# A new hand-written order of TensorE's work in causal attention, with other delays in the planner that orders the other engines

## The chip, the cores and the metric

The kernel runs on one core of one Trainium2 chip. The metric is device time in microseconds (us) of one execution. An interval or a range of runs stands beside each time.

## The reference, cut to what matters

The network has two layers. The input x is 16 batches of 1024 tokens of 256 channels. The first layer's attention part and feed-forward part, the second layer's norm, its q, k, v projections and its feed-forward part are computed in the first 850 us or so, and the change does not touch them. What it touches is the second layer's attention, with 16 heads of 16 channels, a linear position bias and a causal mask:

```python
att = jnp.einsum('bhqd,bhkd->bhqk', q, k) * (1.0 / np.sqrt(HD))
att = att + build_alibi_bias(NH, Tx)[None]
causal = jnp.tril(jnp.ones((Tx, Tx), dtype=bool))
att = jnp.where(causal[None, None], att, -jnp.inf)
att = jax.nn.softmax(att, axis=-1)
y = jnp.einsum('bhqk,bhkd->bhqd', att, v)
y = y.transpose(0, 2, 1, 3).reshape(Bx, Tx, Cx)
return y @ o_w + o_b
```

Here Bx = 16, Tx = 1024, NH = 16, HD = 16. The second layer returns x plus this plus its feed-forward part.

## The kernel before, in words

`prepare` and `project` compute everything up to the operands of the second attention and leave q, k, v, the residual and the feed-forward part in DRAM. `attend` does the attention. It works on 64 groups t: four groups of 4 heads for each of 16 batches. For one group the work is this.

- **keys** and **load** (SyncE's queue): the operands of the maxima pass (`t_qm`, `t_km`) and those of the second pass (`t_q`, `t_k`, `t_v`) come from DRAM into one of three buffer sets, for the group three ahead. The keys go once group t's last maxima are out of TensorE, the load once its last `weigh` is. A load is thirteen transfers of q and k and one of v, in three pieces; keys are two pieces of seven.
- **max** (19 units): TensorE computes scores into one of two slots of PSUM `t_a` (L1571), two matmuls side by side in the array's rows, and VectorE reduces each slot to negated maxima (L1717). With two slots, unit n waits until unit n-2 has been reduced.
- **join**, **split**, **rows**, **lift**, **spread**: VectorE joins the maxima, GpSimd splits them into three bf16 parts, TensorE transposes them into a slot (`rows`, L1583), ScalarE copies them to SBUF (`lift`, L1665) and issues their **write** to DRAM (L1667). Some time later ScalarE waits for that write to have landed and issues the **read** that spreads them over rows of the group's q operand (`spread`, L1673). The first score matmul of the group in the second pass waits for the read.
- **exp** (38 pieces): TensorE computes scores minus maxima into one of three banks of PSUM `t_r` (L1613), and ScalarE exponentiates each bank (L1656). Piece n waits until ScalarE has read piece n-3. GpSimd masks the diagonal tiles (L1794).
- **weigh** (12): TensorE multiplies probabilities by v into `t_y` (L1629), four heads side by side, in fp32. After the fourth and the twelfth a half of the result is turned, divided and turned back by VectorE and GpSimd (L1730, L1734, L1815, L1741), and for every second group split by ScalarE and GpSimd (L1681, L1823).
- **out** (4 for each batch): TensorE projects the result of a batch into a slot (L1596), twelve matmuls each, and VectorE adds the residual (L1747). SyncE stores the batch and then loads the next batch's residual and feed-forward part.

TensorE's order is written out by hand. `CYCLE` lists 74 entries (kind, number, lateness); period p of the program emits each entry once, for group p minus its lateness. A group's work so runs over some four periods, and what counts is each entry's place in the list plus its lateness. The order of the other four engines comes from `plan()`: it walks through TensorE's order with a table of costs and due times in ns, and whenever an engine of the plan is free it takes the ready entry of the lowest rank. Each engine then executes its list in order, waiting on semaphores. So a due time in the planner does not delay anything on the chip by itself. It sets behind which instruction of ScalarE the `spread` stands:

```python
def lifted(t, end):
    pl.issue.append((end, "lift", t, 0))
    pl.give("ACT", end + 8000, t - 0.5, ("spread", t, 0), 330)
...
def spread(t):
    act.wait_ge(s_mw, 16 * (t + 1))
```

The planner gives `lift` 530 ns and adds 110 ns to every end. SyncE's list holds a wait for each `lift` as well, at its planned place between the transfers.

Of the kernel before, what the change touches and what calls it, by code (L numbers as in the profile page):

```python
# [8 lines left out]
ACT = mybir.ActivationFunctionType  # L9
# [1180 lines left out]
def max_units():  # L1190
# [17 lines left out]
A_SLOTS, RING_BANKS, SLOTS = 2, 3, 6  # L1208
BUFS = 3
CYCLE = (  # L1210
    ("max", 6, 12), ("max", 0, 12), ("exp", 29, 14), ("exp", 30, 14), ("weigh", 4, 14), ("exp", 31, 14),
    ("exp", 32, 14), ("exp", 33, 14), ("max", 18, 12), ("max", 13, 12), ("weigh", 5, 14), ("weigh", 6, 14),
    ("exp", 34, 14), ("exp", 35, 14), ("max", 11, 11), ("max", 15, 11), ("exp", 36, 14), ("exp", 37, 14),
    ("weigh", 7, 14), ("max", 12, 11), ("exp", 0, 13), ("exp", 1, 13), ("exp", 2, 13), ("max", 10, 11),
    ("weigh", 8, 14), ("rows", 0, 12), ("exp", 3, 13), ("exp", 4, 13), ("exp", 5, 13), ("max", 4, 11),
    ("max", 14, 11), ("weigh", 9, 14), ("exp", 6, 13), ("exp", 7, 13), ("max", 2, 11), ("exp", 8, 13),
    ("exp", 9, 13), ("exp", 10, 13), ("max", 9, 11), ("weigh", 10, 14), ("exp", 11, 13), ("exp", 12, 13),
    ("max", 5, 11), ("weigh", 11, 14), ("exp", 13, 13), ("exp", 14, 13), ("exp", 15, 13), ("max", 1, 11),
    ("max", 8, 11), ("exp", 16, 13), ("exp", 17, 13), ("weigh", 0, 13), ("out", 0, 14), ("out", 2, 15),
    ("out", 1, 14), ("exp", 18, 13), ("exp", 19, 13), ("exp", 20, 13), ("max", 16, 11), ("max", 7, 11),  # L1220
    ("exp", 21, 13), ("exp", 22, 13), ("weigh", 1, 13), ("max", 17, 11), ("exp", 23, 13), ("exp", 24, 13),
    ("exp", 25, 13), ("out", 3, 15), ("max", 3, 11), ("weigh", 2, 13), ("weigh", 3, 13), ("exp", 26, 13),
    ("exp", 27, 13), ("exp", 28, 13),
)
OUTS = 4

# [59 lines left out]
def plan():  # L1286


    pl = Planner()
# [7 lines left out]

    def lifted(t, end):
        pl.issue.append((end, "lift", t, 0))
        pl.give("ACT", end + 8000, t - 0.5, ("spread", t, 0), 330)  # L1300

    def weighted(t, c, end):
        def scaled(end):
# [20 lines left out]
    def possible(kind, t, x):  # L1324
        ready = 0.0
        if kind in ("max", "rows", "out") and len(slot_freed) >= A_SLOTS:
            ready = pl.when(*slot_freed[-A_SLOTS])
        if kind == "exp" and len(ring_freed) >= RING_BANKS:
            ready = pl.when(*ring_freed[-RING_BANKS])
        if kind == "max" and t > 1:  # L1330
            ready = max(ready, pl.when("join", t - 2, 0))
        if kind == "rows":
            ready = max(ready, pl.when("split", t, 0))
        if kind == "exp":
            r = PIECES[x][0]
            if x == 0:
                ready = max(ready, pl.when("spread", t, 0) + 4500)
            n = NQ * t + r - SLOTS
            if n >= 0 and x == FIRST_PIECE[r]:
                ready = max(ready, pl.when("weighed", n // NQ, n % NQ) - 250)  # L1340
        if kind == "weigh":
            ready = max(ready, pl.when("masked", t, x))
            if KEY_QUADS[x][0] == 0 and t + KEY_QUADS[x][1] > 0:
                ready = max(ready, pl.when("swap", t, 0) if KEY_QUADS[x][1] else pl.when("swap", t - 1, 1))
        if kind == "out":
            ready = max(ready, max(pl.when("ylow", NG * t + n, 2 * x // OUTS) for n in (1, 3)))
            ready = max(ready, pl.when("shift", t, 2 * x + 1))
        return ready + pl.HOP

    now, layout = 0.0, "exp"  # L1350
    for rank, kind, t, x in cyclic():
        pl.settle(now)
        while possible(kind, t, x) > now:
            soon = min([max(e[0], pl.free[n]) + 1 for n, todo in pl.todo.items() for e in todo] or [pl.FAR])
            now = max(now + 1, min(possible(kind, t, x), soon))
            pl.settle(now)
# [11 lines left out]
        elif kind == "rows":  # L1368
            now += 80
            slot_freed.append(("lift", t, 0))  # L1370
            pl.give("ACT", now + 165, rank, ("lift", t, 0), 530, lambda end, t=t: lifted(t, end))
        elif kind == "exp":
            r, h0 = PIECES[x]
# [538 lines left out]
```

## Time and profile before

| | us |
|---|---|
| median of 3 runs (2586.49 to 2591.39) | 2587.26 |
| the profiled execution: its own time | 2587.26 |
| the profiled execution: span from first to last instruction | 2585.5 |

The span is cut in the page into 40 slices of some 65 us. The first 13 and part of the 14th are the two layers up to the second attention; `attend` begins at some 877 us. A window's row has each engine's busy time with its count of instructions behind it, then the share of full speed at which TensorE's clock was granted, the mean busy share of the 16 DMA engines (a little over 1 when all are full) and GB/s. A matmul's end is modelled in this profile, so that busy TensorE does not by itself say that it is never held up: the distance from one row's start to the next row's start does.

### The profile page before, as it was taken

How to read it: one execution, taken by the hardware profiler on the slowest of the kernel's cores; microseconds unless marked ns; L12 is line 12 of the kernel's file. 1: busy time of each engine (PE TensorE's matmuls, PEld its weight loads, DVE VectorE, ACT ScalarE, POOL GpSimd, SP SyncE). 2: the span in 40 equal slices, each digit the busy share in tenths (PEclk: the TensorE clock that was granted, in tenths of full speed). 3: DMA queues.
4: the chain of work that ended last, by engine and by line, in shares of the span. 5: the costliest groups of instructions: out<-in, count | busy, mean ns of one | idle time of the engine just before them, and what ended most of it. 6: DMA issues, size and time to landing. Idle time of an engine off the chain costs nothing.

```text
span 2585.5 us, 56476 instructions
## 1 busy us (share of the span) xinstructions
PE 2471.9 (96%) x21670; PEld 1412.7 (55%) x21670; DVE 2179.0 (84%) x3022; ACT 1852.1 (72%) x3375; POOL 1123.0 (43%) x1436
## 2 busy tenths in 40 slices
PE   6769989999999689999999999999999999999998
PEld 4559988999999433444444434444444344444443
DVE  3458878888888789999999999998999999989992
ACT  2248768888887358777777787777777877777776
POOL 3335545555555215344344353443443534434434
PEclk9889999999999779999999999999999999999999
DMA  2015565555554677858777778597777786877762
GB/s 77 1 37 165 177 168 177 176 179 176 177 174 157 169 118 142 158 101 165 144 118 148 122 146 160 100 166 142 120 148 115 151 162 99 162 146 121 148 90 67
DMA packets 355167, 353.46 MB, mean 137 GB/s; under 512 B 112024, under 2 KB 280366, under 8 KB 354496
## 3 DMA queue, kind: packets, MB, share of 16 engines
q1 hardware_dynamic: 345794, 346.33, 61.8%
q10 hardware_dynamic: 9104, 3.51, 0.8%
q8 instruction: 172, 2.82, 0.5%
q14 instruction: 97, 0.79, 0.1%
HBM read 228.62 MB, written 120.06 MB: 135 GB/s over the span
## 4 chain that ended last, share of the span: by engine, by line
PE 63%; DVE 2%; ACT 1%; issue 0%; POOLq 0%; POOL 0%; ACTq 0%; DVEq 0%
PE t_r L1613 24%; PE t_y L1629 22%; PE t_a L1571 13%; PE t_a L1596 4%; DVE t_mxc L1717 2%; ACT t_prob L1656 1%; PE t_a L1583 0%; DVE t_ysw L1730 0%; POOLq L1410 0%; DVE t_o L1747 0%; POOL t_yn L1815 0%; DVE t_yT L1741 0%; ACT t_yh L1681 0%; DVE t_rec L1734 0%; ACTq L1673 0%
## 5 line engine op out<-in xcount | busy, mean ns | idle before, releaser
L1656 ACT ACTIVATE t_prob<-t_r 128x512 f32<-128x512 f32 (+1 forms) x2432 | 1217.9, 579 | 359.7 <-PE t_r L1613 342.7
L1717 DVE TENSOR_REDUCE t_mxc<-t_a 128x2 f32<-128x1024 f32 (+3 forms) x1216 | 1348.6, 1154 | 92.3 <-PE t_a L1571 92.2
L1613 PE MATMUL t_r<-t_q,t_k 109*128 109x128 bf16 (+4 forms) x4608 | 699.2, 277 | 2.5 <-ACT t_prob L1656 0.6
L1629 PE MATMUL t_y<-t_prob,t_v 128*32 128x512 f32 (+3 forms) x6144 | 628.1, 496 | 0.0
L1613 PEld LDWEIGHTS t_r<-t_q,t_k 102*128 102x128 bf16 (+1 forms) x4608 | 315.3, 98 | 440.7 <-ACT t_prob L1656 278.8
L1571 PE MATMUL t_a<-t_km,t_qm 63*128 63x128 bf16 (+4 forms) x4608 | 410.7, 279 | 28.6 <-DVE t_mxc L1717 19.6
L1794 POOL TENSOR_SCALAR_AFFINE_SELECT t_prob<-t_prob 128x512 f32<-128x512 f32 x512 | 316.6, 634 | 243.9 <-ACT t_prob L1656 235.2
L1571 PEld LDWEIGHTS t_a<-t_km,t_qm 51*128 51x128 bf16 (+1 forms) x4608 | 154.6, 95 | 302.2 <-DVE t_mxc L1717 189.2
L1815 POOL TENSOR_TENSOR t_yn<-t_ysw,t_rec 128x256 f32<-128x256 f32 x128 | 79.4, 620 | 531.3 <-DVE t_rec L1734 531.3
L1629 PEld LDWEIGHTS t_y<-t_prob,t_v 128*32 128x32 f32 x6144 | 134.5, 108 | 183.7 <-issue 114.9
L1168 POOL TENSOR_TENSOR j_part<-p_rest,j_part 128x1024 bf16<-128x1024 f32 x64 | 138.1, 2158 | 143.4 <-ACT j_part L985 143.4
L909 PE MATMUL j_b<-j_x1s,p_w_hi 128*128 128x512 f32 x512 | 160.6, 395 | 1.7 <-DVE j_ffn L1124 1.7
L1138 POOL TENSOR_TENSOR j_rstd<-j_ve,j_neghalf 128x4 f32<-128x4 f32 x64 | 92.8, 1451 | 130.0 <-DVE j_ve L1049 130.0
L1823 POOL TENSOR_TENSOR t_yl<-t_yT,t_yh 128x512 fp32r<-128x512 f32 x64 | 81.4, 1272 | 102.1 <-ACT t_yh L1681 102.1
L1730 DVE STREAM_TRANSPOSE t_ysw<-t_y 128x512 f32<-128x512 f32 x128 | 90.2, 705 | 40.1 <-PE t_y L1629 40.1
L991 ACT CAST j_mixs<-p_mix 128x1024 fp32r<-128x1024 f32 x64 | 67.4, 1054 | 59.0 <-DVE p_mix L1057 59.0
L902 PE MATMUL j_b<-p_w_hi,j_x1s 128*128 128x256 f32 x512 | 95.7, 282 | 10.8 <-DVE p_rest L1071 10.8
L909 PEld LDWEIGHTS j_b<-j_x1s,p_w_hi 128*128 128x128 f32 x512 | 94.3, 189 | 21.0 <-issue 1.9
L902 PE MATMUL j_b<-p_w_hi,j_xT 128*128 128x256 f32 x512 | 99.7, 288 | 2.5 <-DVE j_xT L1052 2.5
L909 PE MATMUL j_b<-j_x1s,p_w_lo 128*128 128x512 f32 x256 | 100.7, 393 | 0.0
L902 PE MATMUL j_b<-p_w_hi,j_mixs 128*128 128x256 f32 x512 | 98.1, 286 | 0.0
L902 PE MATMUL j_b<-p_w_hi,j_ksq 128*128 128x256 f32 x512 | 96.8, 284 | 0.0
(203 smaller groups left out, 3626.0 us busy)
## 6 DMA issues: line engine op xcount, KB each, us to landing
t_q<-scr_q SPq DMA_DIRECT2D x384, 128.0 KB
t_k<-scr_k SPq DMA_DIRECT2D x384, 128.0 KB
scr_q<-j_part SPq DMA_DIRECT2D x96, 256.0 KB, 3.4
scr_k<-j_part SPq DMA_DIRECT2D x96, 256.0 KB, 2.6
t_qm<-scr_q SPq DMA_DIRECT2D x384, 64.0 KB
t_km<-scr_k SPq DMA_DIRECT2D x384, 64.0 KB
scr_v<-j_v SPq DMA_DIRECT2D x32, 544.0 KB, 5.0
t_v<-scr_v SPq DMA_DIRECT2D x64, 272.0 KB
```

The lines of the kernel that those rows point to most:

```text
L902: mm = pe.matmul(bk[:, t * D:(t + 1) * D], src[x][:, k, t * P:(t + 1) * P], weight[y][:, k, :], start=(n == 0), stop=(n == len(TERMS) - 1))
L909: mm = pe.matmul(bk[:, c * MS:(c + 1) * MS], weight[y][:, k, c * P:(c + 1) * P], src[x][:, k, :], start=(n == 0), stop=(n == len(TERMS) - 1))
L1138: pool.tensor_tensor(rstd[:, z, :], ve[:, z, :], neghalf[:, :], ALU.pow).then_inc(s_rs[z], 1)
L1168: pool.tensor_tensor(part[:, slot_of(n, m), 2, :, :], rest[:, n, :, :], part[:, slot_of(n, m), 1, :, :], ALU.subtract).then_inc(s_lo[n], 1)
L1571: mm = pe.matmul(abank[n % A_SLOTS][:, 512 * e + at + lo:512 * e + at + hi], q_max[t % BUFS][64 * e:64 * e + depth, h, i * P:(i + 1) * P], ...
L1596: mm = pe.matmul(abank[n % A_SLOTS][:, two * D:(two + 1) * D], y[:, f, q0:q0 + P], w[:, f, :], start=(k == 0), stop=(k == len(terms) - 1))
L1613: mm = pe.matmul(ring[n % RING_BANKS][:, s * w + lo:s * w + hi], k_op[z][0:deep, h0 + s, j * P:(j + 1) * P], q_op[z][0:deep, h0 + s, q0 + ...
L1629: mm = pe.matmul(ybank[32 * h:32 * h + 32, q0 - 512 * c:q0 - 512 * c + w], v[t % BUFS][:, j, h * VW:h * VW + 32], prob[:, (NQ * t + r) % S ...
L1656: nc.scalar.activation(prob[:, q % SLOTS, h0:h0 + m, 0:w], ring[n % RING_BANKS][:, 0:m * w].rearrange("p (h n) -> p h n", h=m), ACT.Exp).t ...
L1717: V.tensor_reduce(out, data, AX.X, ALU.max, negate=True).then_inc(s_au, 1)
L1730: V.transpose(ysw[:, c, :, :].rearrange("p b d -> p (b d)"), ybank[:, :]).then_inc(s_y, 1)
L1794: pool.affine_select(piece, piece, [[0, GH], [1, P]], ALU.is_ge, zero, base=0, channel_multiplier=-1).then_inc(s_mask, 1)
```

## The change

The list `CYCLE` is replaced by another order of the same 74 entries, with other latenesses (3 to 8 in place of 11 to 15; a number common to all of them has no effect). And the planner has two other due times: the `spread` is due 4000 ns after the end of the `lift` in place of 8000, and the first `exp` piece of a group 4000 ns after the `spread` in place of 4500.

```diff
 CYCLE = (
-    ("max", 6, 12), ("max", 0, 12), ("exp", 29, 14), ("exp", 30, 14), ("weigh", 4, 14), ("exp", 31, 14),
-    ("exp", 32, 14), ("exp", 33, 14), ("max", 18, 12), ("max", 13, 12), ("weigh", 5, 14), ("weigh", 6, 14),
-    ("exp", 34, 14), ("exp", 35, 14), ("max", 11, 11), ("max", 15, 11), ("exp", 36, 14), ("exp", 37, 14),
-    ("weigh", 7, 14), ("max", 12, 11), ("exp", 0, 13), ("exp", 1, 13), ("exp", 2, 13), ("max", 10, 11),
-    ("weigh", 8, 14), ("rows", 0, 12), ("exp", 3, 13), ("exp", 4, 13), ("exp", 5, 13), ("max", 4, 11),
-    ("max", 14, 11), ("weigh", 9, 14), ("exp", 6, 13), ("exp", 7, 13), ("max", 2, 11), ("exp", 8, 13),
-    ("exp", 9, 13), ("exp", 10, 13), ("max", 9, 11), ("weigh", 10, 14), ("exp", 11, 13), ("exp", 12, 13),
-    ("max", 5, 11), ("weigh", 11, 14), ("exp", 13, 13), ("exp", 14, 13), ("exp", 15, 13), ("max", 1, 11),
-    ("max", 8, 11), ("exp", 16, 13), ("exp", 17, 13), ("weigh", 0, 13), ("out", 0, 14), ("out", 2, 15),
-    ("out", 1, 14), ("exp", 18, 13), ("exp", 19, 13), ("exp", 20, 13), ("max", 16, 11), ("max", 7, 11),
-    ("exp", 21, 13), ("exp", 22, 13), ("weigh", 1, 13), ("max", 17, 11), ("exp", 23, 13), ("exp", 24, 13),
-    ("exp", 25, 13), ("out", 3, 15), ("max", 3, 11), ("weigh", 2, 13), ("weigh", 3, 13), ("exp", 26, 13),
-    ("exp", 27, 13), ("exp", 28, 13),
+    ("weigh", 1, 6), ("exp", 19, 6), ("exp", 20, 6), ("max", 8, 4), ("exp", 21, 6), ("out", 0, 7), ("out", 2, 8),
+    ("out", 3, 8), ("exp", 22, 6), ("max", 17, 4), ("exp", 23, 6), ("exp", 24, 6), ("max", 6, 4), ("exp", 25, 6),
+    ("weigh", 2, 6), ("weigh", 3, 6), ("exp", 26, 6), ("exp", 27, 6), ("max", 18, 4), ("max", 0, 4),
+    ("exp", 28, 6), ("exp", 29, 6), ("exp", 30, 6), ("weigh", 4, 6), ("exp", 31, 6), ("exp", 32, 6),
+    ("exp", 33, 6), ("max", 15, 4), ("max", 14, 4), ("exp", 34, 6), ("exp", 35, 6), ("weigh", 5, 6),
+    ("weigh", 6, 6), ("max", 12, 3), ("max", 13, 3), ("exp", 36, 6), ("exp", 37, 6), ("exp", 0, 5),
+    ("weigh", 7, 6), ("max", 11, 3), ("exp", 1, 5), ("exp", 2, 5), ("exp", 3, 5), ("max", 2, 3), ("weigh", 8, 6),
+    ("max", 9, 3), ("exp", 4, 5), ("exp", 5, 5), ("out", 1, 7), ("exp", 6, 5), ("max", 10, 3), ("weigh", 9, 6),
+    ("max", 4, 3), ("exp", 7, 5), ("exp", 8, 5), ("exp", 9, 5), ("max", 16, 3), ("exp", 10, 5), ("weigh", 10, 6),
+    ("weigh", 11, 6), ("exp", 11, 5), ("exp", 12, 5), ("max", 7, 3), ("max", 1, 3), ("exp", 13, 5),
+    ("exp", 14, 5), ("exp", 15, 5), ("weigh", 0, 5), ("rows", 0, 4), ("exp", 16, 5), ("exp", 17, 5),
+    ("exp", 18, 5), ("max", 3, 3), ("max", 5, 3),
 )
...
     def lifted(t, end):
         pl.issue.append((end, "lift", t, 0))
-        pl.give("ACT", end + 8000, t - 0.5, ("spread", t, 0), 330)
+        pl.give("ACT", end + 4000, t - 0.5, ("spread", t, 0), 330)
...
             if x == 0:
-                ready = max(ready, pl.when("spread", t, 0) + 4500)
+                ready = max(ready, pl.when("spread", t, 0) + 4000)
```

## Rows read from the trace of the kernel before

**Rows 1.** The page: TensorE's granted clock in 40 slices.

```profile
PEclk9889999999999779999999999999999999999999
```

**Rows 2.** Windows of two groups: length; PE, PEld, DVE, ACT, POOL; clock; DMA share.

```profile
1500.40:1524.90 24.50, 24.50 (x242) 9.47 (x241) 23.00 (x26) 19.80 (x41) 15.16 (x21) 1.00 0.68 114
...
1549.20:1576.50 27.30, 27.30 (x267) 12.26 (x265) 24.51 (x28) 19.92 (x41) 8.32 (x15) 1.00 0.62 102
```

**Rows 3.** Timeline of TensorE: start, length, what, how many.

```profile
1504.55 0.85 PE L1629 MATMUL t_y<-t_prob,t_v 128*32 128x384 f32 x8
1505.34 0.39 PE L1571 MATMUL t_a<-t_km,t_qm 51*128 51x384 bf16 x4
1505.66 0.99 PE L1613 MATMUL t_r<-t_q,t_k 102*128 102x512 bf16 x3
1506.58 0.34 PE L1571 MATMUL t_a<-t_km,t_qm 51*128 51x256 bf16 x4
...
1518.56 0.26 PE L1583 MATMUL t_a<-t_identb,t_mpart 128*96 128x128 bf16 x1
1518.65 0.73 PE L1613 MATMUL t_r<-t_q,t_k 109*128 109x128 bf16 x6
...
1525.62 0.61 PE L1613 MATMUL t_r<-t_q,t_k 102*128 102x512 bf16 x2
1526.17 1.06 PE L1629 MATMUL t_y<-t_prob,t_v 128*32 128x512 f32 x8
1527.16 0.82 PE L1613 MATMUL t_r<-t_q,t_k 102*128 102x512 bf16 x3
1527.92 0.61 PE L1571 MATMUL t_a<-t_km,t_qm 51*128 51x512 bf16 x6
1528.46 0.66 PE L1613 MATMUL t_r<-t_q,t_k 102*128 102x512 bf16 x2
```

**Rows 4.** Timeline of ScalarE: the maxima's copy, write and read.

```profile
1543.47 0.31 ACTq L1667 DMA_DIRECT2D scr_m<-t_mrows  x1
...
1550.66 0.24 ACTq L1673 DMA_DIRECT2D t_q<-scr_m  x1
```

**Rows 5.** The same view, one group earlier.

```profile
1518.85 0.26 ACT L1665 COPY t_mrows<-t_a 96x128 bf16<-96x128 bf16 x1 [0.31 <-PE t_a L1583]
1519.14 0.31 ACTq L1667 DMA_DIRECT2D scr_m<-t_mrows  x1
...
1527.65 0.24 ACTq L1673 DMA_DIRECT2D t_q<-scr_m  x1
```

**Rows 6.** Timeline of SyncE's queue: a load in the steady state.

```profile
1524.45 0.26 SPq L85 DMA_DIRECT2D t_q<-in_q_pos  x1
...
1530.44 0.42 SPq L93 DMA_DIRECT2D t_v<-scr_v  x1
```

**Rows 7.** Windows: the DMA engines' share during one load and two writes.

```profile
924.00:930.00 6.00, 6.00 (x41) 2.93 (x41) 4.97 (x5) 4.32 (x11) 2.50 (x4) 0.50 1.10 145
1494.60:1502.40 7.80, 7.80 (x90) 3.15 (x88) 7.21 (x10) 7.10 (x16) 2.49 (x4) 1.00 0.99 261
1519.10:1520.60 1.50, 1.50 (x18) 0.44 (x17) 0.91 (x3) 1.11 (x4) 1.05 (x2) 1.00 0.39 100
...
1527.00:1538.00 11.00, 11.00 (x109) 4.03 (x106) 10.62 (x12) 8.71 (x18) 5.20 (x6) 1.00 1.12 153
```

**Rows 8.** L1667, write of 924.0 us: its row and its landing.

```profile
L1667 ACTq DMA_DIRECT2D scr_m<-t_mrows x1: 354/354/354, 924.0 to 924.0; - x1
...
DMA to landing us min/median/max: 6.5/6.5/6.5
```

**Rows 9.** L1667, all 64 writes: landing times.

```profile
DMA to landing us min/median/max: 1.4/3.2/7.8
```

**Rows 10.** Timeline of SyncE's queue before that write, at the stage's start.

```profile
920.69 0.48 SPq L85 DMA_DIRECT2D t_q<-in_q_pos  x1
```

**Rows 11.** Groups by line, 877 to 921 us, before the first `exp`.

```profile
L1717 DVE TENSOR_REDUCE t_mxc<-t_a 128x2 f32<-128x1024 f32 (+3 forms) x40 | 43.5, 1162 | 0.7 <-PE t_a L1571 0.6
```

## The prediction

> **What bounds the kernel now.** I read the page's clock line first, then the windows of single groups, the timeline of TensorE inside them, the waits' queue partner (ScalarE), and last the writes and the DMA engines. The clock is at nine tenths of full speed or more from slice 16 to the end, and lower at the start of the attention stage (the two 7s) [rows 1]. Three busy columns matter in a group's window [rows 2]: without projections it lasts 24.5 us, in which VectorE works 23.0, ScalarE 19.8 and TensorE all the time. Two projections make it 27.3, 2.8 more; two of each kind make a batch of some 104 us. VectorE gains only 1.5 of those 2.8, so it isn't what fills a group. Does TensorE really stream? Starts tell [rows 3]: three whole `exp` pieces and the change to the next kind take 0.76 us (1527.16 to 1527.92), two 0.55, a whole `weigh` 0.99, one of 384 columns 0.79, a `max` alone 0.32, two together 0.54. So a `max` is 0.22 and a change of kind 0.10. One row stands out: 1505.66 to 1506.58 is 0.92 where 0.76 is due. I put everything that TensorE waits in a group at 0.35 us, an estimate: that 0.16 and as much again for places of some 0.05. TensorE is the bound, with no slack to pay for a new wait.
>
> **The change, by parts.** *The order.* Both lists hold the same work. Counted in the lists, kinds change 38 times a group before and 39 times after: 0.10 x 64 = +6 us. Nothing else of TensorE's own work differs. What can be won is the 0.35 us of waits, 22 us in 64 groups; by the spacing of pieces I see no reason that more or less is waited (runs of two or three `exp` between `max` and `weigh` in both), and take 0, with 22 us to either side as bounds. The group's overlap is the same too: by place and lateness the first `max` stands 2.08 periods ahead of the group's `exp` 0 before and 2.05 after, the last `weigh` 1.31 and 1.30 behind it. The projections are a pair and two singles a batch in both: 0.
>
> *The maxima's way through DRAM.* This is what moves. `rows` stood 0.93 periods ahead of its group's `exp` 0 and now stands 0.58 ahead, 14.2 us of 24.4. More important is what it meets. Before, `rows` stood 0.24 periods ahead of `weigh` 11, which frees the load. The load runs from 1524.45 [rows 6], 5.3 us after the write was issued at 1519.14 [rows 5]: the write goes out just ahead of it, with the DMA engines' share at 0.39 [rows 7]. Now `rows` follows `weigh` 11: between them stand `exp` 11, 12, `max` 7, 1, `exp` 13, 14, 15 and `weigh` 0. By the rows that is 0.39 (`weigh` 11 has 128 columns, and 128 fewer cost 0.20) + 0.55 + 0.54 + 0.76 + 0.99 = 3.2 us; the load is issued when that `weigh` is done, some 0.5 us after it begins, the write 0.58 us after `rows` begins (1518.56 to 1519.14 [rows 3, 5]). So the write leaves 3.2 + 0.6 - 0.5 = 3.3 us into every load. From about 2.5 to 13.5 us of a load the DMA engines are full, share 1.12 [rows 7].
>
> The trace has one write at that very place, in the first groups: load from 920.69 [rows 10], write at 924.0, 3.3 us in, share 1.10 [rows 7]. It landed after 6.5 us [rows 8]. Over all 64 writes landing takes 1.4, median 3.2, at most 7.8 [rows 9]; the 7.8 is the write of 1494.6, at a share of 0.99 [rows 7], when a batch's residual is loaded. I take 6.5, with 3.2 and 7.8 as bounds.
>
> The Trainium skill ("DMA: Bandwidth & Descriptors", "Queues, rings and completion order") says that an engine of the DMA serves the queues in turn, packet by packet, so that ScalarE's write would not stand behind SyncE's backlog; the same page ("Anatomy of one DMA") gives some 2.0 us as the fixed cost of a transfer. By that the wait computed below is 0 and the sum ends 88 us lower. The trace agrees only at a low share.
>
> *ScalarE meets the write too early.* The planner's due time sets where `spread` stands among the pieces. At 8000 ns it was issued 8.5 us after the write (1519.14 to 1527.65 [rows 5]) or 7.2 (1543.47 to 1550.66 [rows 4]), one piece apart. The slowest write took 7.8 and stood in a group of the longer distance. At 4000 it comes 4.5 us after the write, or up to 1.3 us earlier. With the write at 6.5 ScalarE stands for 2.0 us or more, once in each group. Behind it in ScalarE's queue stand the next `exp` pieces. Behind those wait TensorE, three pieces on, and GpSimd's masks.
>
> What the three banks hide, in a group without projections, counted from the start of `rows`: 0.09 for itself, `exp` 16 to 18 0.76, `max` 3, 5 0.43 (they are narrower), `weigh` 1 0.79, `exp` 19, 20 0.55, `max` 8 0.32, `exp` 21, 22 0.55, `max` 17 0.32, `exp` 23, 24 0.55, `max` 6 0.27, `exp` 25 0.31, `weigh` 2, 3 0.8, `exp` 26, 27 0.55, `max` 18, 0 0.54, so `exp` 28 is due at 6.8. TensorE is through piece 24 at 4.3; ScalarE begins some 0.4 us behind it, takes 0.52 a piece (19.8 us for 38 [rows 2]) and ends it at some 5.2, where it meets the spread. The write lands at 0.58 + 6.5 = 7.1, issuing the read takes 0.24 [rows 4], piece 25 is read from 7.4 to 7.9. `exp` 28 starts 1.1 us late, and as pieces then follow at ScalarE's 0.52 us and not at 0.22, `exp` 30 is 1.65 late. I take 1.6. When one projection (1.4 us of TensorE, half of the 2.8) stands behind `exp` 21, the spread is met after piece 21, some 3.8, and `exp` 25 waits for piece 22: 2.0 late. With two projections there `exp` 22 itself is only due at 5.9: 0.6 late. A batch loses 1.6 + 1.6 + 2.0 + 0.6 = 5.8 us. The last three groups have no load beside them, so 61 groups or 15.25 batches: **+88 us**. With a landing of 7.1 it is 125, with 5.5 it is 33, below 4.5 it is 0. Nothing takes it back, since TensorE has no slack.
>
> *The read.* It is issued 7.4 us after `rows`, and `exp` 0 is due at 14.2, itself late by 1.6. The rows give no landing for the read; the write's largest, 7.8, stands for it: 15.2 against 15.8, hidden. *SyncE's queue* now has its wait for `lift` in the middle of a load. Its issuing takes 6.4 us (1524.45 to 1530.87) and `lift` is done at 3.3: 0, and only the 272 KB of v is behind it. *The start.* Before the first `exp` VectorE reduces maxima at 1.16 us each while TensorE has half a clock [rows 11]. The first `rows` moves from behind 23 of these units to behind 29, and the first `exp` from 41 to 40. The write comes 7 us later, lands in at most 7.8, and the read follows: up to 3 us late, I take +1. *The end*: 0, lateness is alike.
>
> **Sum.** The profiled execution's own time is 2587.3, which is also the median. 2587.3 + 6 + 88 + 1 = 2682 us, +3.7%.
>
> **Rivals.** *A, the forecast*: a wait of ScalarE for the write in nearly all groups, TensorE late by 1 to 2 us each: 2630 to 2740 us.
> *B, the write lands within 4.5 us anyway*, because a steady load leaves it its turns: for it, half of all writes take 3.2 us or less [rows 9]; against it, those went out with the engines at a low share, and the one that met a load took 6.5 [rows 8]. Then +6 +1 and up to 22 us of waits either way: 2570 to 2616. Its lower half is the side faster than before: with the 0.35 us of waits gone from each group 2587 - 22 + 7 = 2572. It decides if the landing stays under 4.5 us.
> *C, VectorE's slots.* From `max` 11 to `max` 16 the new list has six units with 6.2 us of TensorE between first and last; five reductions at 1.16 us and, if it falls there, a turn of `t_y` (some 1 us, an estimate: a smaller pass than a reduction) make 6.8. With two slots 1.2 us of that is covered, and VectorE is not behind at that place unless the stretch before it was as dense. If it is, 0.6 us a group: 2587 + 7 + 38 = 2632, without A.
> *D, the clock*: TensorE's waits of 2 us in 26 could draw the granted clock down, as between 877 and 921 us, where it had half of the time to wait [rows 1, 11]. At a share of 0.95 over the stage's 1650 us it adds 85 us to A: some 2770. Against it: in those stretches TensorE was free for half of the time, here for a fifteenth.
>
> **How the numbers follow.** Chances: A 0.58, B 0.30, C 0.09, D 0.03. A difference under 0.2%, 5 us, can't be told from none in this kernel. Of B I give 0.13 to faster, 0.09 to the same and 0.08 to slower, since the extra change of kind pulls up and the waits may go either way. That makes faster 0.13, same 0.09, slower 0.78. The range reaches from inside B, 2577, to 2740, landing near 7.3 us in all groups; what is outside is some 0.08 below and 0.10 above. A's own range is 2630 to 2740.
>
> **What the profile after would show.** The landing of L1667 with a median near 6.5 us (in B under 4.5); L1673 issued at the moment the write lands, 6 to 7 us after L1667, and not 4.5; ScalarE's longest idle stretch in each group ahead of the piece behind it, and starts of L1613 behind `weigh` 3 and `max` 0 off by 1 to 2 us; a group near 26 us where it was 24.5, VectorE's busy time unchanged at 23.0. C would show in waits of L1571 for L1717. I am wrong if the write lands quickly inside a load, if ScalarE's list has the spread behind more pieces than 4.5 us' worth, or if the new order saves more of TensorE's waits than I found to be there.

## The result, and the profile after

The changed kernel takes **2679.25 us** (median of 4 runs, 2675.48 to 2687.61); the kernel before takes 2587.9 us (4 runs, 2586.49 to 2591.39). The ratio is 1.0356, with a 95% interval of 1.033 to 1.0384: slower by 3.6%. The profiled execution of the changed kernel took 2693.73 us by itself, with a span of 2691.1; it is the longest of this kernel's runs on record, 14 us above the median, and what is read from its trace holds for it.

The page after: the granted clock by slices, against [rows 1], and the chain of work that ended last. From slice 15 on the clock's digits are nines here as before, so what the clock does in single groups has to be read from windows.

```profile
PEclk9889989999999599999999999999999999999999
...
PE t_y L1628 19%; PE t_r L1612 19%; DMA scr_m<-t_mrows 11%; PE t_a L1570 10%; PE t_a L1595 2%; ACT t_prob L1655 2%; DVE t_mxc L1716 2%; ACT t_mrows L1664 0%; PE t_a L1582 0%; ACTq L1672 0%; POOLq L1409 0%; ACT t_yh L1680 0%; DVE t_ysw L1729 0%; DVE t_o L1746 0%; POOL t_yn L1814 0%
```

(Lines of `attend` are one lower than before.) A DMA stands in the chain with 11% of the span: the write of the maxima. The chain before, by engine, has no DMA:

```profile
PE 63%; DVE 2%; ACT 1%; issue 0%; POOLq 0%; POOL 0%; ACTq 0%; DVEq 0%
```

The view of that write's line answers to [rows 9], and says who waited for it:

```profile
L1666 ACTq DMA_DIRECT2D scr_m<-t_mrows x64: 310/375/376, 910.8 to 2640.4; - x64
...
  ACT t_prob L1655: 87.0, 37
...
DMA to landing us min/median/max: 1.4/5.9/9.2
```

The median landing went from 3.2 to 5.9 us, and ScalarE idles 87.0 us for it, in 37 stretches that the view can name. TensorE's waits for ScalarE, ahead of the score pieces, were all but zero before (the last two numbers of the page's row: idle 2.5 us in all, 0.6 of it for ScalarE), and are 61.1 us after:

```profile
L1613 PE MATMUL t_r<-t_q,t_k 109*128 109x128 bf16 (+4 forms) x4608 | 699.2, 277 | 2.5 <-ACT t_prob L1656 0.6
...
PE t_r L1612 <- ACT t_prob L1655: 61.1, 72, 3.2
```

Windows of three neighbouring groups, `rows` to `rows`, answer to [rows 2]. The first has two projections, the other two have none:

```profile
1513.00:1540.30 27.30, 27.30 (x267) 12.31 (x265) 24.76 (x28) 19.83 (x40) 8.29 (x15) 1.00 0.96 215
1540.30:1570.20 29.90, 27.50 (x243) 10.28 (x241) 23.93 (x25) 19.65 (x40) 16.16 (x22) 0.89 0.47 94
1570.20:1595.70 25.50, 24.89 (x243) 9.42 (x241) 23.45 (x26) 19.52 (x40) 10.34 (x17) 1.00 0.67 110
```

The group of two projections is as long as before, to 0.1 us. The others are longer by 1 to 5 us, with busy times of VectorE and ScalarE within 1 us of those before. The second row holds two losses at once. Here is its start in the timelines of ScalarE, then of TensorE:

```profile
1540.30 0.38 ACTq L1666 DMA_DIRECT2D scr_m<-t_mrows  x1
1540.72 1.09 ACT L1655 ACTIVATE t_prob<-t_r 128x512 f32<-128x512 f32 x2 [0.45 <-PE t_r L1612]
1541.69 0.62 ACT L1680 CAST t_yh<-t_yT 128x512 fp32r<-128x512 f32 x1
1542.19 3.06 ACT L1655 ACTIVATE t_prob<-t_r 128x512 f32<-128x512 f32 x6
1547.63 0.24 ACTq L1672 DMA_DIRECT2D t_q<-scr_m  x1
1547.92 2.07 ACT L1655 ACTIVATE t_prob<-t_r 128x512 f32<-128x512 f32 x4 [2.67 <-DMA scr_m<-t_mrows]
```

```profile
1545.24 0.86 PE L1628 MATMUL t_y<-t_prob,t_v 128*32 128x256 f32 x16
1546.03 0.39 PE L1612 MATMUL t_r<-t_q,t_k 102*128 102x512 bf16 x1
1548.57 0.61 PE L1612 MATMUL t_r<-t_q,t_k 109*128 109x128 bf16 x2 [2.15 <-ACT t_prob L1655]
...
1551.47 1.94 PE L1628 MATMUL t_y<-t_prob,t_v 128*32 128x512 f32 x8
1553.34 1.14 PE L1612 MATMUL t_r<-t_q,t_k 109*128 109x128 bf16 x6
...
1558.78 1.06 PE L1628 MATMUL t_y<-t_prob,t_v 128*32 128x512 f32 x8
1559.78 0.39 PE L1570 MATMUL t_a<-t_km,t_qm 51*128 51x512 bf16 x2
```

The write leaves at 1540.30 and lands 7.3 us later. ScalarE is through its pieces at 1545.25, stands 2.4 us at the spread, and issues the read the moment the write has landed. TensorE runs on for what the banks hold, then stands 2.15 us. That is the wait. Then the second loss: the whole `weigh` behind it takes 1.87 us from start to start (1551.47 to 1553.34), against 1.00 at 1558.78 and 0.99 before [rows 3]. The granted clock was 0.89 in this window, which makes some 6.6 us at half, 1.2 GHz (2 x 0.11 x 29.9). The trace's clock records have the one stretch at half from 1547.9 us on, so it began inside the idle stretch.

### The profile page after: what moved, and what is told of

It reads as the page before. It is cut to its first block, busy times and chain, and to the rows that moved or that the text cites. A ratio compares the mean times of both kernels' runs of the same rounds, so it can differ in the third digit from the quotient of the medians.

```text
span 2691.1 us, 56476 instructions
## 1 busy us (share of the span) xinstructions
PE 2511.4 (93%) x21670; PEld 1421.7 (53%) x21670; DVE 2209.8 (82%) x3022; ACT 1842.1 (68%) x3375; POOL 1124.2 (42%) x1436
## 4 chain that ended last, share of the span: by engine, by line
PE 51%; DMA 11%; ACT 3%; DVE 2%; issue 1%; ACTq 0%; POOLq 0%; POOL 0%; DVEq 0%
PE t_y L1628 19%; PE t_r L1612 19%; DMA scr_m<-t_mrows 11%; PE t_a L1570 10%; PE t_a L1595 2%; ACT t_prob L1655 2%; DVE t_mxc L1716 2%; ACT t_mrows L1664 0%; PE t_a L1582 0%; ACTq L1672 0%; POOLq L1409 0%; ACT t_yh L1680 0%; DVE t_ysw L1729 0%; DVE t_o L1746 0%; POOL t_yn L1814 0%
## 5 line engine op out<-in xcount | busy, mean ns | idle before, releaser
L1612 PE MATMUL t_r<-t_q,t_k 109*128 109x128 bf16 (+4 forms) x4608 | 736.8, 280 | 68.9 <-ACT t_prob L1655 61.1
L1570 PE MATMUL t_a<-t_km,t_qm 63*128 63x128 bf16 (+4 forms) x4608 | 424.8, 281 | 28.4 <-DVE t_mxc L1716 19.5
L1628 PEld LDWEIGHTS t_y<-t_prob,t_v 128*32 128x32 f32 x6144 | 141.7, 109 | 166.1 <-issue 111.7
```

The lines of the kernel that those rows point to most:

```text
L1570: mm = pe.matmul(abank[n % A_SLOTS][:, 512 * e + at + lo:512 * e + at + hi], q_max[t % BUFS][64 * e:64 * e + depth, h, i * P:(i + 1) * P], ...
L1612: mm = pe.matmul(ring[n % RING_BANKS][:, s * w + lo:s * w + hi], k_op[z][0:deep, h0 + s, j * P:(j + 1) * P], q_op[z][0:deep, h0 + s, q0 + ...
L1628: mm = pe.matmul(ybank[32 * h:32 * h + 32, q0 - 512 * c:q0 - 512 * c + w], v[t % BUFS][:, j, h * VW:h * VW + 32], prob[:, (NQ * t + r) % S ...
```

## The experiments

Eight kernels were run, in two sets, each set beside runs of the kernel before on its own chip (2591.65 us in the first, 2589.69 in the second). The ratios below are against those.

**1. The new order, the old due times.**

```diff
-        pl.give("ACT", end + 4000, t - 0.5, ("spread", t, 0), 330)
+        pl.give("ACT", end + 8000, t - 0.5, ("spread", t, 0), 330)
...
-                ready = max(ready, pl.when("spread", t, 0) + 4000)
+                ready = max(ready, pl.when("spread", t, 0) + 4500)
```

> The new order of TensorE kept, both due times of the planner back at 8000 and 4500 ns, so that ScalarE meets the spread some 8.4 us after the write instead of 4.5. My theory (ScalarE meets the write before it has landed): the write still takes about 6 us, ScalarE no longer waits for it, and the time falls from 2679 to 2590 to 2610 us; up to some 1 us a group may come back as a wait of TensorE for the read, since it is issued 3 us later and the first exp piece stands 14.2 us behind rows (then up to 2650). Rival, the order itself (VectorE's slots, other waits) costs the time: it stays at 2660 to 2690 us.

Measured: 2603.79 us (2602.32 to 2604.99), ratio 1.0048 (1.0033 to 1.0063). The lists of TensorE, VectorE and SyncE are those of the changed kernel; `spread` stands behind 11 to 16 pieces instead of 6 to 9. The landing is as slow as in the changed kernel, and no wait for it is left in the view of waits:

```profile
DMA to landing us min/median/max: 1.4/6.0/9.2
```

So of some 91 us, 75 to 80 go with the place of the spread. TensorE waits for a read once, 0.2 us.

**2. The old order, the new due times.**

```diff
-        pl.give("ACT", end + 8000, t - 0.5, ("spread", t, 0), 330)
+        pl.give("ACT", end + 4000, t - 0.5, ("spread", t, 0), 330)
...
-                ready = max(ready, pl.when("spread", t, 0) + 4500)
+                ready = max(ready, pl.when("spread", t, 0) + 4000)
```

> The old order kept, only the two due times as in the changed kernel (4000 and 4000 ns). TensorE's and SyncE's lists are those of before. My theory: the write goes out ahead of the load and lands within 3.6 us in three groups of four, no wait there; in the fourth it meets the residual's load and takes 7.2 us, ScalarE waits 2.5 us, TensorE is 1.5 to 2.3 us late, 16 times: 2612 to 2625 us. Rival, the due times alone make the loss: 2650 to 2680. Rival, the order alone: 2588, no change.

Measured: 2663.89 us (2659.7 to 2667.84), ratio 1.028 (1.0263 to 1.0296). Where the waits come was right, how much they cost was far too low. The view of waits has them in 16 groups, one a batch:

```profile
ACT t_prob L1656 <- DMA scr_m<-t_mrows: 39.3, 16, 2.8
```

But each batch lost 4.5 us (72 us in 16), not 1.5 to 2.3. By its time alone the run lies in the range of the rival "the due times alone make the loss". And it has the price right: the old order with the new due times costs 72 us, the new order with the old ones 12, both together 91. So the shorter due times cost nearly as much without the new order as with it. What my theory has right is the place: by the starts of `rows`, the group whose write meets the residual's load went from 24.5 to 28.7 us, and the other three groups of a batch are within 0.3 us of their lengths before. The timeline of TensorE in one of these groups shows what I had left out:

```profile
1417.39 0.60 PE L1613 MATMUL t_r<-t_q,t_k 102*128 102x512 bf16 x2
1417.92 0.34 PE L1571 MATMUL t_a<-t_km,t_qm 51*128 51x256 bf16 x4
1418.19 0.43 PE L1629 MATMUL t_y<-t_prob,t_v 128*32 128x128 f32 x8
1418.55 0.60 PE L1613 MATMUL t_r<-t_q,t_k 102*128 102x512 bf16 x2
1421.65 0.39 PE L1613 MATMUL t_r<-t_q,t_k 102*128 102x512 bf16 x1 [2.50 <-ACT t_prob L1656]
1421.97 0.63 PE L1571 MATMUL t_a<-t_km,t_qm 51*128 51x128 bf16 x12
1422.53 0.93 PE L1613 MATMUL t_r<-t_q,t_k 102*128 102x512 bf16 x2
1423.39 1.94 PE L1629 MATMUL t_y<-t_prob,t_v 128*32 128x512 f32 x8
1425.26 1.21 PE L1613 MATMUL t_r<-t_q,t_k 102*128 102x512 bf16 x3
1426.41 0.61 PE L1571 MATMUL t_a<-t_km,t_qm 51*128 51x512 bf16 x6
```

TensorE idles 2.50 us, and the window 1422.7 to 1426.1 has a granted clock of 0.50:

```profile
1422.70:1426.10 3.40, 3.40 (x13) 0.51 (x12) 2.67 (x3) 1.65 (x4) 0.00 (x0) 0.50 1.07 180
```

In it the same list of instructions takes 0.86 instead of 0.55, 1.87 instead of 0.99, 1.15 instead of 0.76 [rows 3]: 1.6 us lost. Added to the wait of 2.5 that is 4.1 of the 4.5 us. A us at half clock costs 0.46 us here (1.58 / 3.4). That price is from this one stretch; where it is used below, the result is an estimate.

**3. The changed kernel, the load issued behind the write.** SyncE's list alone differs.

```diff
-                pl.issue += [(now + 3000 * z, "load", t, z) for z in range(LOAD_PIECES)]
+                pl.issue += [(now + 7500 + 2500 * z, "load", t, z) for z in range(LOAD_PIECES)]
```

> The changed kernel with SyncE's list alone altered: a group's load is issued behind the wait for lift, not ahead of it; lists of all other engines, the two due times of 4000 among them, are the same. My theory: the write no longer meets full DMA engines, its median landing falls from 5.9 us to 2 to 4 us, ScalarE's wait goes in most groups, and the time falls to 2590 to 2615 us. Rival, the write is slow for a reason other than the load, or the wait is not what costs: 2665 to 2690 us.

Measured: 2630.34 us (2615.97 to 2637.6), ratio 1.0144 (1.011 to 1.0178), some 50 us less than the changed kernel, and some 15 more than the upper end of what I expected. The write's landing in its line's view, and ScalarE's wait for it in the view of waits:

```profile
DMA to landing us min/median/max: 1.4/2.8/9.1
```

```profile
ACT t_prob L1655 <- DMA scr_m<-t_mrows: 12.4, 9, 3.9
```

Nothing but the load's place has changed, and the landing is halved: it was the load that made the write slow. Of the nine waits left, one is the first groups' (3.9 us); the other eight are in the groups where a batch's residual was loaded just before (issued 12 us ahead of the write, with keys behind it; the write lands after 4.4 to 6.5 us there and after at most 3.7 in the others): the same trouble with another transfer. The profiled execution (span 2614.2) is the quickest of the four. Its TensorE waits 13.3 us for ScalarE, which is most of what separates it from experiment 1 (span 2601.1, 3.1 us of such waits). Why the other three take 13 to 22 us more than it is not shown: they have no trace, only clocks of 0.972 to 0.974 against 0.975.

**4. The changed kernel, the spread due at 2000 ns.**

```diff
-        pl.give("ACT", end + 4000, t - 0.5, ("spread", t, 0), 330)
+        pl.give("ACT", end + 2000, t - 0.5, ("spread", t, 0), 330)
```

> The changed kernel with the spread due 2000 ns after the lift instead of 4000: ScalarE meets it some 2 us earlier, and waits some 2 us longer for the same landing. My theory: those 2 us go over to TensorE one for one in the 61 groups with a load, +90 to +125 us, to 2770 to 2805 us; more if the granted clock falls further. Rival, the banks hide most of such a wait or the order is the cause: within 20 us of 2679.

Measured: 2847.38 us (2836.54 to 2851.68), ratio 1.0984 (1.0951 to 1.1017), +168 us against the changed kernel, 42 us above the upper end of what I expected of the waits. The wait and the time at half clock both grow. Mean granted clock and ScalarE's and TensorE's waits:

```profile
core 0: 2842.2 us, clock 0.938
```

```profile
ACT t_prob L1655 <- DMA scr_m<-t_mrows: 195.5, 55, 6.4
...
PE t_r L1612 <- ACT t_prob L1655: 159.8, 87, 6.5
```

TensorE's waits rise from 61.1 to 159.8 us, +99. The clock of 0.938 over 2842.2 us is 352 us at half, against 183 us in the changed kernel's profiled execution (2 x 0.034 x 2691.1); at 0.46 that is +78 us. Together 177. Span against span, which is what these two traces can be held to, 151 were measured (median against median 168), so the sum is too high by 26 and one of its terms or their overlap is not right. That the clock is a third to a half of the loss is an estimate.

**5. The old order, the spread due at 5000 ns**, to tell the wait from the clock.

```diff
-        pl.give("ACT", end + 8000, t - 0.5, ("spread", t, 0), 330)
+        pl.give("ACT", end + 5000, t - 0.5, ("spread", t, 0), 330)
```

> The old order of TensorE, the spread due 5000 ns after the lift (the first exp piece 4500 after the spread, as before). With 4000 a batch lost 4.3 us in its one group with a late write (7.1 to 7.3 us): 2.5 us of waiting, then a stretch of 3.4 to 6.8 us in which the clock was granted at half. Here the spread stands one piece further down (10 pieces behind lift instead of 9), and ScalarE waits 2.0 us or less. Theory 1 (wait plus clock, the clock falls only behind a long enough idle stretch): most of those stretches at half vanish and the loss of a batch falls to 1.5 to 2.5 us: 2612 to 2635 us. Theory 2 (the wait alone, one for one): 0.5 us less a batch: 2650 to 2660 us.

Measured: 2628.33 us (2626.76 to 2630.91), ratio 1.0152 (1.0138 to 1.0165). The batch's loss went from 4.5 to 2.4 us for one piece, 0.52 us, of delay. TensorE's waits fell from 40.8 to 23.0 us:

```profile
core 0: 2625.0 us, clock 0.970
```

```profile
PE t_r L1613 <- ACT t_prob L1656: 23.0, 17, 1.9
```

The clock rose from 0.965 to 0.970, from 186 to 158 us at half: 28 us, worth 13. With 18 from the waits that is 31 of the 33 us between the two spans. Theory 1 has the right size, but the stretches at half did not mostly vanish: about half of them did. How often an idle stretch of 1.9 us or less is followed by one is not regular in these traces. And TensorE's waits fell by 1.1 us a batch for 0.52 us of delay, which no row explains.

**6. The changed kernel, the spread due at 6000 ns.**

```diff
-        pl.give("ACT", end + 4000, t - 0.5, ("spread", t, 0), 330)
+        pl.give("ACT", end + 6000, t - 0.5, ("spread", t, 0), 330)
```

> The changed kernel with the spread due 6000 ns after the lift, the first exp piece still 4000 after it. The write takes 5.9 us in the median; ScalarE meets the spread some 6.4 us behind it, in the group with two projections earlier. Theory 1: almost no wait and no stretches at half clock: 2600 to 2612 us, like 8000. Theory 2 (the loss is spread evenly over 4000 to 8000): 2635 to 2645 us.

Measured: 2608.33 us (2604.3 to 2614.43), ratio 1.0076 (1.0064 to 1.0088). With 2000, 4000, 6000 and 8000 ns the new order takes 2847, 2679, 2608 and 2604 us: steep up to the landing of 5.9 us, flat behind it.

**7. The new order with one change of kind less** (due times of 8000 and 4500).

```diff
-    ("max", 4, 3), ("exp", 7, 5), ("exp", 8, 5), ("exp", 9, 5), ("max", 16, 3), ("exp", 10, 5), ("weigh", 10, 6),
+    ("max", 4, 3), ("exp", 7, 5), ("exp", 8, 5), ("exp", 9, 5), ("exp", 10, 5), ("max", 16, 3), ("weigh", 10, 6),
```

> The new order with 8000 and 4500 ns (2604 us), and in CYCLE max 16 behind exp 10 instead of ahead of it, so that the kinds change 38 times a group and not 39. By 0.10 us for a change: 6 us less, 2598 us. Rival: four exp pieces in a row wait for a bank, which takes back 0.1 us or more a group: 2604 or above.

Measured: 2613.05 us (2612.68 to 2614.71), ratio 1.0093 (1.008 to 1.0106): 9 us more than with the change of kind left in (some 12 by the ratios), where 6 less were expected. The rival holds. No row of the view of waits names a bank, but the starts show it. Here are `exp` 7 to 10, `max` 16 and the start of `weigh` 10, first in experiment 1, then in this run:

```profile
1552.98 0.81 PE L1612 MATMUL t_r<-t_q,t_k 109*128 109x128 bf16 x10
1553.72 0.39 PE L1570 MATMUL t_a<-t_km,t_qm 51*128 51x512 bf16 x2
1554.04 0.40 PE L1612 MATMUL t_r<-t_q,t_k 109*128 109x128 bf16 x4
1554.37 0.86 PE L1628 MATMUL t_y<-t_prob,t_v 128*32 128x256 f32 x16
```

```profile
1557.27 1.32 PE L1612 MATMUL t_r<-t_q,t_k 109*128 109x128 bf16 x14
1558.52 0.39 PE L1570 MATMUL t_a<-t_km,t_qm 51*128 51x512 bf16 x2
1558.84 0.86 PE L1628 MATMUL t_y<-t_prob,t_v 128*32 128x256 f32 x16
```

The same work takes 1.39 us there and 1.57 here. The change of kind is gone and its 0.10 us with it, but the four pieces in a row take 1.25 us where 0.74 + 0.23 are due: 0.28 us of waiting, and a bank is the only thing that a piece other than the first waits for. That is +0.18 us a group, 11.5 us in 64. The planner's lists for the other engines changed as well, but all other distances between TensorE's starts in this group are the same within 0.02 us. So a count of the changes of kind doesn't order such lists: here a fourth piece in a row costs more than the change saves.

**8. Both remedies at once**: experiment 3's load, and the spread due at 6000 ns.

```diff
-                pl.issue += [(now + 3000 * z, "load", t, z) for z in range(LOAD_PIECES)]
+                pl.issue += [(now + 7500 + 2500 * z, "load", t, z) for z in range(LOAD_PIECES)]
...
-        pl.give("ACT", end + 4000, t - 0.5, ("spread", t, 0), 330)
+        pl.give("ACT", end + 6000, t - 0.5, ("spread", t, 0), 330)
```

> The changed kernel with the load issued behind lift and the spread due at 6000 ns: both remedies at once. The write lands after 2.7 us, in the group with the residual 5.7; no wait of ScalarE for it anywhere. If nothing but these waits and the clock separates the changed kernel from the one before, apart from the extra changes of kind, it stands at 2600 to 2606 us, like the spread at 8000 alone. Rival: a cost of the load's place itself keeps it above 2615.

Measured: 2695.2 us (2692.12 to 2701.82), ratio 1.0412 (1.0399 to 1.0426). Wrong by 90 us: two remedies, each of which helps alone, are slower together than either and than no remedy. ScalarE waits for the write only once, 2.3 us (landing 2.9 us in the median). What waits is in this timeline of TensorE. The read had been issued at 1494.58, as ScalarE's timeline behind it shows, and the load at 1488.5, with the write:

```profile
1501.64 0.60 PE L1570 MATMUL t_a<-t_km,t_qm 51*128 51x512 bf16 x4
1502.18 0.63 PE L1612 MATMUL t_r<-t_q,t_k 109*128 109x128 bf16 x8
1504.23 0.38 PE L1612 MATMUL t_r<-t_q,t_k 109*128 109x128 bf16 x2 [1.42 <-issue]
```

```profile
1494.58 0.24 ACTq L1672 DMA_DIRECT2D t_q<-scr_m  x1
```

In all of this trace:

```profile
PE t_r L1612 <- issue: 64.3, 42, 3.5
```

"issue" is what the view says when it can't name the releaser. The piece is a group's `exp` 0, and besides its bank TensorE waits there for that group's load, issued three groups earlier, and for the read. The bank was free: its last piece, `exp` 35, had been read by ScalarE at 1500.7. The read is the cause, and the trace shows it, though no view does: it records the increments of the read's semaphore. The last one of this read came at 1504.14, 9.6 us after the issue, and TensorE started 0.09 us later. The same holds for all 42 of these waits; together they are the 64.3 us. With about 27 us for the clock (0.966 against 0.975 in experiment 6, at 0.46) that is 91 of the 93 us between the spans of the two runs.

Why the read is slow: it runs beside the load's backlog (a DMA share of 1.13 for 1494.6 to 1504.2). The spread at 6000 issues it 6.0 to 7.3 us into the load, and it takes 8.3 us in the median. Experiment 3 issued it mostly 2.8 to 5.7 us into the load, and it took 5.7; experiment 6, mostly 9.4 to 10.5 us into it, and it took 5.3. Why the place between them is the slowest is not shown. In one group of four of this run SyncE's queue holds the second half of the load back behind a store, and there the read lands in 2 us and nothing waits.

No version tried beats the kernel before; the best of the new order, 2604 us, is 0.5% behind it.

## Why the prediction was right, and where its steps were not

**The time.** 2682 was forecast, 2679.25 measured, the mechanism that of the forecast (rival A). Part of the agreement is that two sizes were off in opposite directions.

- *TensorE is the bound and has no slack for a wait.* Right. Every wait of TensorE shows in the group's length, 27.3 us where it has none and 25.5 or more for 24.5 where it has one. Experiment 1, in which they are gone, returns 75 us (80 by the ratios).
- *The write now meets the load and takes 6.5 us.* Right in kind, 5.9 in the median. Experiment 3 moved the load alone and the landing fell to 2.8. The rule of the Trainium skill ("DMA: Bandwidth & Descriptors", "Queues, rings and completion order"), that the engines serve the queues in turn, did not save the write in any group with a load. The trace does not show the turns themselves; the shortest landing beside a load is 5.1 us.
- *ScalarE meets the write too early, 4.5 us behind it.* Right: ScalarE is through its pieces 5.0 us behind the write in the group shown and stands 2.4 us. With 8000 no such wait is left, with 6000 2.3 us in all, with 2000 it is more than doubled.
- *TensorE 5.8 us late in a batch, from the waits alone.* Mis-sized. The mean from `rows` to `rows`, by the first and last start in the line's view (902.1 to 2528.2 us before, 910.2 to 2639.7 after, 63 groups), went from 25.81 to 27.45 us, 6.6 us a batch in the profiled execution. The change of clock from 0.976 to 0.966 is 59 us more at half, or 27 us at 0.46 each, 1.7 a batch. Experiment 1, by the same starts (912.4 to 2549.1 us for 63 groups), puts the order at 0.7 a batch. So the waits are 4.2 us a batch, not 5.8; the view of waits agrees, with 61.1 us or 4.0 a batch. By the forecast's own arithmetic a landing of 5.9 in place of 6.5 gives 3.4 (0.6 less in three groups, and nothing in the one with two projections, where indeed nothing is late). It misses that the landings are not alike: against experiment 1, the four groups of a batch are longer by 0.0 (two projections behind `rows`), 1.0, 1.3 (one projection) and 3.3 us, and the 3.3 are in the group whose write also has the residual's load ahead of it and lands after 5.9 to 8.3 us. The forecast had given that group 1.6.
- *The clock* was named as a rival of its own (D, 3 in 100, at 2770 us), as if it came with all the waits or not at all. It came with some of them: the trace's clock records have twelve stretches at half between 1000 us and the last group, ten of them in the groups whose write has the residual's load ahead of it. Its share of the loss in the profiled execution is about a quarter, an estimate; in the median run, shorter by 14 us, it is likely less. Waits of 4.2 and a clock of 1.7 sum to 5.9 a batch, where the forecast had 5.8 for the waits alone. That the total agrees so closely is luck: one step was left out of the sum, and another was too large by as much.
- *Change of kind, +6 us.* The order with no wait left costs 12 us against the runs beside it (2603.79 to 2591.65), twice that, of which the changes are 6 by the rows. The other 6 are within the 22 either way that I gave the waits between pieces, which I had put at 0; where in the list they are is not shown. Experiment 7 shows one place of that kind, a fourth piece in a row, at 0.28 us.
- *The read is hidden.* Right for the changed kernel: by its semaphore's records the read took 5.6 us in the median and at most 6.9. But the bound of 7.8, taken from the write for want of a row, was too low for the read: it took up to 9.1 us in the kernel before, where 22.7 us lie between `rows` and `exp` 0, and 9.7 in experiment 8.
- *The start*, +1: `rows` of the first group is 8 us later, where 7 was worked out for the write; the first `exp` is 0.4 us later. Nothing of it can be told apart in the total.

## What to carry to other kernels

A due time of this kind decides which queue stands still, and for how long, when the transfer behind it is late: take it from landings measured beside the traffic that will be there, with both ends in sight, the write that must have landed and the read that must still land. In an engine that has no slack, a wait can cost more than its length: here a batch lost 4.5 us for a wait of 2.5, and the clock made up most of the difference. Remedies that each help alone are to be measured together before they are called additive.

## What the runs showed of the hardware that I had not expected

- A TensorE that idles 2.15 to 2.50 us, in a stage where it else streams, ran at half of full clock from within 1.1 us of the idle stretch's end, for 3.4 us in one case (granted clock 0.50 from 1422.7 to 1426.1 us) and for some 6.6 us in another. Over the new order with due times of 8000, 4000 and 2000 ns the mean clock went 0.974, 0.966, 0.938 as TensorE's waits for ScalarE went from 3 to 61 to 160 us.
- A 24 KB write to DRAM took 1.4 us with the DMA engines near idle (share 0.09), 2.8 in the median at the head of a load, 5.9 when issued 3.4 us into one, up to 9.2, though it was issued from another queue than the load. A 24 KB read of three rows took 2 us where no load was beside it and up to 9.7 inside one.
